# B diagonals from doubled bf16 values, and another order of the side work at a block's opening

**Profile.** One profiled execution on the slowest core, in us unless ns is written; L12 is line 12 of the kernel. 1 busy time (PEld: TensorE's weight loads), 2 busy tenths in 40 slices (PEclk: granted clock), 3 DMA queues, 4 the chain that ended last, 5 costly groups with the idle time before them and its releaser, 6 DMA issues.

```text
span 3159.6 us, 56729 instructions; the slowest of 8 cores (3128.6 to 3159.6 us)
## 1 busy us (share of the span) xinstructions
PE 2513.4 (80%) x16928; PEld 1279.3 (40%) x16928; DVE 2883.4 (91%) x1858; ACT 2241.2 (71%) x2984; POOL 2484.3 (79%) x1203
## 2 busy tenths in 40 slices
PE   4857888887788888877888888777788888679997
PEld 1323444444334444443344444433344444334443
DVE  3888999999999999999999999999899999968855
ACT  3448888787778887877888878778677776535532
POOL 1337999998979999999799999998899999933200
PEclk8977999999779999998699999986899999889999
DMA  8822122123131221231212212313655543175641
GB/s 218 294 65 77 58 61 63 54 63 98 57 84 61 61 63 54 63 98 58 84 61 61 63 51 63 98 57 94 173 134 141 160 114 88 51 253 187 207 147 67
DMA packets 298981, 316.23 MB, mean 100 GB/s; under 512 B 119837, under 2 KB 224317, under 8 KB 298239
## 3 DMA queue, kind: packets, MB, share of 16 engines
q1 hardware_dynamic: 294528, 299.49, 31.7%
q0 software_dynamic: 4160, 13.12, 1.4%
HBM read 217.87 MB, written 94.67 MB: 99 GB/s over the span
## 4 chain that ended last, share of the span: by engine, by line
DVE 32%; issue 26%; PE 23%; ACT 11%; DMA 5%; DVEq 1%; POOL 1%; SPq 1%; ACTq 0%; POOLq 0%
DVE hb L1583 22%; PE psb L1009 5%; ACT da L1344 4%; PE psY L1025 4%; PE psG L970 3%; PE psG L924 3%; PE psP L1088 2%; DMA wstage<-w_in 2%; DVE cacc L1499 1%; PE psG L941 1%; PE psP L1098 1%; PE psG L910 1%; DMA uc<-u_hbm 1%; DVE xlnb L1652 1%; DVE Lt L1655 1%
## 5 line engine op out<-in xcount | busy, mean ns | idle before, releaser
L1814 POOL TENSOR_TENSOR prod<-hb,warena 128x1024 bf16<-128x1024 bf16 x960 | 2069.2, 2185 | 168.1 <-DVE hb L1583 151.9
L1344 ACT ACTIVATE da<-dt,acol 128x1024 f32<-128x1024 f32 x1024 | 1167.8, 1148 | 475.7 <-DVE hb L1583 468.3
L1583 DVE TENSOR_TENSOR_SCAN hb<-da,hstate,psb 128x1024 bf16<-128x1024 f32 x512 | 1155.0, 2322 | 23.3 <-PE psb L1009 15.2
L1583 DVE TENSOR_TENSOR_SCAN hb<-da,psb 128x1024 bf16<-128x1024 f32 x512 | 1128.7, 2265 | 49.2 <-PE psb L1009 40.0
L1009 PE MATMUL psb<-warena,dut 128*128 128x128 bf16 x8192 | 676.5, 230 | 266.9 <-DVE hb L1583 254.5
L1009 PEld LDWEIGHTS psb<-warena,dut 128*128 128x128 bf16 x8192 | 537.6, 103 | 659.7 <-issue 608.8
L1025 PE MATMUL psY<-prod,ident 128*128 128x512 bf16 x2048 | 660.6, 407 | 36.4 <-DVE ybf L1555 31.3
L924 PE MATMUL psG<-xb,wsl 128*128 128x512 bf16 x1536 | 411.4, 392 | 53.3 <-ACT dt L1232 27.6
L924 PEld LDWEIGHTS psG<-xb,wsl 128*128 128x128 bf16 x1536 | 149.3, 100 | 261.1 <-issue 107.2
L941 PE MATMUL psG<-xip,csl 128*128 128x512 bf16 x768 | 205.8, 392 | 32.3 <-ACT dt L1232 16.9
L1841 POOL TENSOR_TENSOR ra<-va,mhalf 128x2 f32<-128x2 f32 x16 | 11.1, 691 | 253.3 <-DVE va L1636 253.3
(11 more groups left out here) (135 smaller groups left out, 2613.3 us busy)
## 6 DMA issues: line engine op xcount, KB each, us to landing
wsl<-w_hbm SPq DMA_DIRECT2D x96, 256.0 KB, 2.8
wsl<-y_hbm SPq DMA_DIRECT2D x96, 256.0 KB, 3.7
wstage<-w_in SPq DMA_DIRECT2D x16, 1024.0 KB, 12.2
usb<-u_hbm SPq DMA_DIRECT2D x64, 256.0 KB, 2.8
zsb<-z_hbm SPq DMA_DIRECT2D x64, 256.0 KB, 3.8
y_hbm<-ybf SPq DMA_DIRECT2D x64, 256.0 KB, 3.1
xf<-x_fm SPq DMA_DIRECT2D x16, 1024.0 KB, 7.2
Lt<-x_tm SPq DMA_DIRECT2D x32, 512.0 KB, 6.9
```

Of the source, the lines that this page charges most:

```text
L1344: e.activation(out=da[i % NDA][:, :], in_=dt32[g % 2][:, :], func=AF.Exp, scale=acol[:, dc * 16 + n:dc * 16 + n + 1]).then_inc(s_da, 1)
L1583: e.tensor_tensor_scan(hb[Q % 2][:, (n % GN) * SH:(n % GN + 1) * SH], da[i % NDA][:, :], psb[i % 2][:, :], hstate[:, col:col + 1] if sh el ...
L1814: e.tensor_tensor(prod[i % NPR][:, :], hb[(i // GN) % 2][:, n % GN * SH:(n % GN + 1) * SH], warena[:, 16384 + n * SH:16384 + (n + 1) * SH] ...
```

**Old kernel.**

- median of 3 runs: 3158.99 us (3156.98 to 3166.48)
- profiled execution, its own time: 3161.14 us
- its span on the slowest core: 3159.6 us
- VectorE busy: 2883.4 us, 91% of the span
- TensorE busy: 2513.4 us, 80%
- GpSimd busy: 2484.3 us, 79%
- ScalarE busy: 2241.2 us, 71%
- mean granted TensorE clock, by core: 0.911 to 0.918

**Task.**

```python
xz = x @ in_proj_w;  xi, z = split(xz)          # 2048 channels each
xi = silu(causal_conv4(xi))
x_dbl = xi @ x_proj_w                            # 64 columns for dt, 16 for B, 16 for C
dt = softplus(x_dbl[:, :64] @ dt_proj_w + dt_proj_b)
# per channel d and state n (16 of them), over time t:
h[t] = exp(dt[t] * A[d, n]) * h[t-1] + (dt[t] * u[t]) * B[t, n]
y[t] = sum_n h[t] * C[t, n] + u[t] * D
new_features = (y * silu(z)) @ out_proj_w
```

**Patch.**

`bt` held B as f32, one value per state and 128-step block, and the diagonals were the identity times `bt` with an innermost step of 0. Now ScalarE writes each value twice as bf16, and all three operands of the multiplication go in runs of two elements. In the plan, the two halves of the next block's dt stand beside states 0 and 1 (before: both beside state 0), the first side piece of a block starts beside state 2 (before: 1), and a piece's 8 matmuls are spread over two or three units by a table (before: always 4 and 4). GpSimd adds dt and makes du one state later. A bank's emptying follows its last matmul as before.

```diff
-PLACES = (7, 14)
+PLACES = (8, 14)
 def places(blk):
-    return {0: (12, 14), 15: (1, 3, 5)}.get(blk, (1, 3, 5, 7, 10, 12, 14))
+    return {0: (12, 14), 15: (2, 3, 5)}.get(blk, (2, 3, 5, 7, 10, 12, 14))
+SHARE = {2: (5, 3), 3: (1, 5, 2), 5: (2, 5, 1), 7: (3, 5), 10: (4, 4), 12: (4, 4), 14: (4, 4)}
...
-        if n == 0 and g + 1 < NU:
-            for hh in range(2):
-                put(("dt", g + 1, hh), [base], [1])
+        if n < 2 and g + 1 < NU:
+            put(("dt", g + 1, n), [base + n], [1])
...
             if kind != "xp":
-                put((kind, nxt, j), [base + n, base + n + 1], [4, 4])
+                put((kind, nxt, j), [base + n + k for k in range(len(SHARE[n]))], SHARE[n])
...
-        bt = sb("bt", [128, NTB * N], F32, st)
+        bt = sb("bt", [128, N * NTB * 2], BF16, st)
...
-                    e.activation(out=ap3(bt, 0, [[NTB * N, 128], [N, NTB], [1, N]]),
-                                 in_=ap3(src, 0, [[CS, 128], [32, NTB], [1, N]]),
+                    e.activation(out=bt[:, :],
+                                 in_=ap3(src, 0, [[CS, 128], [1, N], [32, NTB], [0, 2]]),
                                  func=AF.Copy).then_inc(s_gev, 1)
...
                 e.tensor_tensor(
                     ap3(warena, q * GN * NTB * 128,
-                        [[32768, 128], [NTB * 128, GN], [128, NTB], [1, 128]]),
-                    ap3(ident, 0, [[128, 128], [0, GN], [0, NTB], [1, 128]]),
-                    ap3(bt, q * GN, [[NTB * N, 128], [1, GN], [N, NTB], [0, 128]]),
+                        [[32768, 128], [128, GN * NTB], [2, 64], [1, 2]]),
+                    ap3(ident, 0, [[128, 128], [0, GN * NTB], [2, 64], [1, 2]]),
+                    ap3(bt, q * GN * NTB * 2,
+                        [[N * NTB * 2, 128], [2, GN * NTB], [0, 64], [1, 2]]),
                     ALU.mult).then_inc(s_diag, 1)
...
-                    if n == 2 and g + 1 < NU:
+                    if n == 3 and g + 1 < NU:
                         add_dt(g + 1)
-                    if n == 3 and g + 1 < NU:
+                    if n == 4 and g + 1 < NU:
                         make_du(g + 1)
```

More of the change, by code:

```diff
@@ L122 @@
             if kind != "xp":
-                put((kind, nxt, j), [base + n, base + n + 1], [4, 4])
+                put((kind, nxt, j), [base + n + k for k in range(len(SHARE[n]))], SHARE[n])
             elif ("xp", nxt, j) not in TURN:
[L125 to L129, removed]
+                units = sorted({u + k for p in range(3)
+                                for u in [(g * 7 + places(blk).index(n) + p) // 7 * N
+                                          + places(1)[(g * 7 + places(blk).index(n) + p) % 7]]
+                                for k in range(len(SHARE[u % N]))})
+                put((kind, nxt, j), units,
+                    [(NDC * (k + 1)) // len(units) - NDC * k // len(units)
+                     for k in range(len(units))])
         if NSEG * NDC - 14 <= g < NSEG * NDC - 2 and n in OUTS:
```

**Forecast.** The prediction took the kernel as bound by VectorE's 1,024 scans of about 2.3 us from about 245 to 2770 us; 30 + 10 + 30 = 70 us saved gave 3089 us, range 3058 to 3122.

**Effect.** The edit saved 1.3% of the run time.

The changed kernel takes 3120.32 us (median of 4 executions; three lie between 3118.27 and 3120.59), against 3158.99 us: the ratio is 0.987 with a 95% interval of 0.9844 to 0.9896, some 40 us faster. The fourth execution, at 3168.97 us, had one die at a lower granted clock (0.883 to 0.890 against 0.928 to 0.937); executions of that kind are left out of the ratio, and where a traced one was of that kind, only the four cores of the other die are read.

What follows compares the result with a forecast made beforehand.

Steps and rivals of the forecast that it cites:

- the forecast's three terms: 30 us from diagonals between scans, 10 us from those ahead of the first scan, 30 us from waits; sum 70 us.
- Runs of two should give the diagonals the same rate: VectorE's B diagonals would run at the all-bf16 product's rate, twice their old one; estimated 2.6 us each.
- Twelve diagonals between scans give 30 us, four ahead of the first scan 10.: In VectorE's order, twelve diagonals between scans would save 12 x 2.5 = 30 us, four before the first scan 10 us more.
- The waits at a block's opening fall behind a scan that has its psb.: At block openings, dt's 1.93 us bank wait and the first side piece's 1.30 us would fall behind a supplied scan.
- I expect 30 of the 71 us back.: Of VectorE's waits for psb (40.0 + 15.2 us) and da (16.2 us), 30 us would be regained by the new plan.
- Five side matmuls in one unit still fit into a scan: In TensorE's side work, a unit with five side matmuls would still fit into one scan; no size given.
- du comes one state later, but ahead of its transposes: du, made one state later, would still be ready before its transposes; no size given.
- The way to the slower side: Pairs give no faster rate and late du costs TensorE about 0.5 us per block over 60 blocks: 3189 us; slower 0.03.

**Why the prediction was right in direction and too large.**

The main cause of the gain: the 16 B diagonals, which stand in VectorE's own order between and ahead of the scans, went from 82.0 to 45.9 us. From the first diagonal to the last scan's end the stage took 35 us less on the slowest cores, and 41.5 us less by the medians of all eight. With the diagonals alone changed the kernel took 3121 to 3126 us (ratio 0.9903, interval 0.9874 to 0.9932); with the plan alone changed the ratio was 0.9993 (0.9951 to 1.0035). The whole change measured 3120.32 us; 3089 had been forecast, with a range of 3058 to 3122. The time lies inside the range by less than 2 us, although one of the forecast's three terms, 30 us for waits, gave almost nothing.

- *"Runs of two should give the diagonals the same rate" as the plain bf16 product: 2.6 us each.* The mechanism held. The fastest diagonal took 2.259 us for 4,096 elements, 1.8 per ns, against 4.410 before. The fastest plain bf16 product took 0.66 us for 1,024 elements; the 3,072 elements more of a diagonal cost 1.60 us more, 1.9 per ns. The edit changed two things of `bt` at once, its type (f32 to bf16) and its innermost step (0 to 1), and no run has one without the other. The Trainium skill (Vector Engine (DVE) Microarchitecture Reference, 5.1 Performance modes) asks for an innermost step of one and two-byte types on all operands; the trace agrees, also with a middle dimension of step 0 that repeats a pair 64 times.
- *Twelve diagonals between scans give 30 us, four ahead of the first scan 10.* Measured (82.0 - 21.4) - (45.9 - 12.8) = 27.5 us and 21.43 - 12.79 = 8.6 us: 36 in place of 40. The mean is 2.88 us, not 2.6: ten of the sixteen took 2.26 to 2.39 us, and the six that started 1.3 to 2.1 us before the end of a running GpSimd instruction took 3.4 to 4.3 us, which is longer by about that wait. The timeline of the changed kernel shows it, VectorE and GpSimd from 819 us:

```profile
819.09 4.30 POOL L1819 TENSOR_TENSOR prod<-hb,warena 128x1024 bf16<-128x1024 bf16 x2
822.09 3.45 DVE L1536 TENSOR_TENSOR warena<-ident,bt 128x4096 bf16<-128x4096 bf16 x1
823.34 4.39 POOL L1801 TENSOR_TENSOR dt<-dt,spx 128x1024 f32<-128x1024 f32 x1
```

  The diagonal starts at 822.09 while GpSimd's product runs until 823.39. It ends at 825.54, 2.2 us after the product, which is about what a diagonal takes alone. The next GpSimd instruction, usually 2.36 us, takes 4.39 and ends at 827.73, again 2.2 us after the diagonal's end. So each waits until the other has ended. The Trainium skill (SBUF — State Buffer, Who interferes with whom) says that a VectorE instruction with two SBUF inputs contends with a GpSimd instruction that reads SBUF, and that their shared ports are an exclusive lock; the trace agrees.
- *The waits at a block's opening fall behind a scan that has its psb.* (psb is the scan's input from TensorE; a block has 16 states, one scan each. TensorE's side matmuls for later blocks use two PSUM banks in turn, and at an opening the dt matmuls waited for one.) They did: VectorE's waits ahead of the scans of states 1 to 3 fell from 37.5 to 5.1 us (medians of eight cores), and the bank waits ahead of the dt matmuls from 48 to 7 us.
- *"I expect 30 of the 71 us back."* This is the step that failed. The sum of the waits stayed: 71.7 before, 71.0 after. The forecast counted what leaves the openings and not what the same edit does elsewhere. ScalarE does its silus in batches of four to six, between two table loads. The change moved two of the batches (from state 7 to 8, in 12 blocks, and from state 5 to 6, in 15) and the emptying of some banks (from state 9 to 10) by one state, but the transposes of du stayed at 9. In block 11 of the first segment ScalarE was in a batch for 5.6 us. It emptied the banks late, the transposes waited 1.77 and 1.14 us for them, and the psb of state 10 stood behind them. Over all blocks but the first of each segment, the waits at states 8 to 11 rose from 9.7 to 40.8 us. With relu for silu, which takes two table loads out of each batch, they fell to 8.1 us. With the new plan alone, on the old diagonals, they rose as well (to 37.3 us), and the kernel took 0.9993 of before. Another 7 us came up in the first blocks of the segments, where rows of C are spread beside states 1 to 8 as well: there the second half of dt and these rows now contend for the two banks. On the slowest core of the changed kernel 7.6 us stand at states 1 to 3 of these blocks, where the old kernel's had none. That reading comes from the trace; no run isolated it.
- *"Five side matmuls in one unit still fit into a scan", "du comes one state later, but ahead of its transposes".* Nothing in the runs speaks against either. In the case above du was ready 3.1 us before TensorE came to its transposes, and with relu most of the waits at states 8 to 11 went while both stayed as they were.
- *The way to the slower side*, no faster rate and a late du, took no part: the rate doubled, and du was not what the transposes waited for.

With the measured terms the sum is 36 us for the diagonals (34 of them without the plan) and 1 us less waiting, of the 40 us measured. By the stretch from the first diagonal to the last scan's end, in medians of eight cores, the diagonals alone saved 35 to 39 us, the plan alone 10 us, and the plan on top of the new diagonals 3 to 7 us. So the plan may keep a few microseconds of the 30; the ratios are too wide to show it.

What stays open: how the harm divides between the batches' move and the move of the bank-emptyings was not tried apart. Moving the transposes of du one state later is no remedy: that kernel took 3199.9 us or more, as they then collide with the side piece that state 10 has.

**What to carry to other kernels.**

When one operand of an elementwise bf16 instruction is a broadcast value, write the value twice and let every operand run in pairs: here nearly twice the rate (2.26 us in place of 4.41 us), and no more memory, as two bf16 copies take the room of one f32. Before crediting a reordering with the waits that it removes, follow the same double-buffered bank to its next users and ask where the emptying engine will be at that time; a wait that a burst of work on another engine causes can move along when instructions are moved; here it went only when the burst got shorter. Sort the waits by their place in the block before and after: here the sum (71.7 and 71.0 us) hid a move of over 30 us.

**What the runs showed of the hardware that was not expected.**

A short stall of TensorE can cost more than its length. In block 11 of the changed kernel, TensorE waited 1.77 and 1.14 us for a bank. The granted clock was 1.00 of full speed (2.4 GHz) from 672 to 679 us, up to and into the first wait, and 0.58, near the half speed of 1.2 GHz, over the 2 us behind the second. The eight psb matmuls behind it took 0.95 us, where such a group took 0.61 us ahead of the waits, and the next two psY matmuls (the sums over the states) took 1.06 us in place of 0.59. Most of this kernel's matmuls took about 216 or about 314 ns at 128 columns, and about 376 or about 634 ns at 512.

It does not always happen. With the transposes of du moved one state later, the psb group behind a wait of 2.26 us took 1.06 us, but the one behind a wait of 1.76 us, 8 us earlier on the same core, took 0.61 us. In the kernel before, a dt matmul took 0.59 us behind a wait of 1.93 us and another 0.38 us behind one of 1.94 us, at granted clocks of 0.50 and 1.00 in the 2 us around them. Where the clock did fall, the late psb came some 0.3 to 0.5 us later still.
